# Attention on one core: every group written out, and the first group's projections over five PSUM banks in another order

**Profiler page.** How to read it: one execution, slowest core, us unless ns; L and a number is a source line. 1 busy time by engine, 2 the same in 40 slices (tenths; PEclk the granted TensorE clock), 3 DMA queues, 4 the chain that set the end, 5 groups by cost and what they waited for, 6 DMA issues and landing times. The chain is left out here.

```text
span 3422.6 us, 59142 instructions
## 1 busy us (share of the span) xinstructions
PE 2903.8 (85%) x18981; PEld 1567.9 (46%) x18981; DVE 1748.8 (51%) x4468; ACT 1302.8 (38%) x2731; POOL 946.9 (28%) x711
## 2 busy tenths in 40 slices
PE   4499543479999999999999999999999999554898
PEld 4377333134444444444444444444444444244576
DVE  5555363245555555555554555555555555325643
ACT  2255230124444434444444444444444444202343
POOL 3622110213314223042130421412314223004522
PEclk9999765579999999999999999999999999875899
DMA  5563321133141331423314224143141431444541
GB/s 195 168 174 80 113 97 56 52 110 98 53 110 50 110 93 50 115 63 91 102 40 121 81 67 106 39 117 97 53 111 41 119 94 49 120 169 155 175 115 19
DMA packets 178629, 330.92 MB, mean 97 GB/s; under 512 B 49997, under 2 KB 121225, under 8 KB 171687
## 3 DMA queue, kind: packets, MB, share of 16 engines
q1 hardware_dynamic: 154620, 296.42, 29.4%
q0 software_dynamic: 16768, 25.18, 3.4%
q10 hardware_dynamic: 6955, 5.64, 0.5%
HBM read 174.43 MB, written 65.25 MB: 70 GB/s over the span
## 5 line engine op out<-in xcount | busy, mean ns | idle before, releaser
L1870 ACT ACTIVATE a_prob<-a_psS 128x512 f32<-128x512 f32 (+3 forms) x1536 | 729.5, 490 | 842.9 <-PE a_psS L1955 644.9
L1699 DVE CUSTOM_DVE_ANT_0 a_psM<-a_psM,a_hide 128x128 f32<-128x128 f32 (+3 forms) x1040 | 506.7, 501 | 300.1 <-PE a_psM L1940 296.0
L1975 PE MATMUL a_psO<-a_prob,a_V 128*64 128x512 f32 (+3 forms) x3072 | 587.3, 499 | 0.0
L1702 DVE TENSOR_REDUCE a_parts<-a_psM 128x1 f32<-128x512 f32 x520 | 358.2, 689 | 156.7 <-PE a_psM L1940 150.1
L1435 POOL TENSOR_TENSOR a_o_val<-a_o_val,a_o_inv 128x1024 f32<-128x1024 f32 x48 | 111.5, 2352 | 632.5 <-DMA a_o_inv<-s_inverses 632.5
L1951 PE MATMUL a_psS<-a_Q,a_K 99*128 99x512 f16 (+3 forms) x768 | 255.2, 332 | 29.9 <-issue 10.7
L1975 PEld LDWEIGHTS a_psO<-a_prob,a_V 128*64 128x64 f32 x3072 | 181.2, 136 | 205.2 <-issue 158.8
L1951 PE MATMUL a_psS<-a_Q,a_KW 99*128 99x512 f16 (+3 forms) x768 | 255.6, 333 | 13.9 <-ACT a_prob L1870 7.7
L1940 PE MATMUL a_psM<-a_K,a_Q 96*128 96x512 f16 (+3 forms) x780 | 240.1, 332 | 17.6 <-DMA a_K<-s_kr 17.3
L1952 PE MATMUL a_psS<-a_Q,a_KW 96*128 96x512 f16 (+3 forms) x768 | 253.0, 329 | 0.0
L1952 PE MATMUL a_psS<-a_Q,a_K 96*128 96x512 f16 (+3 forms) x768 | 252.6, 329 | 0.0
(11 more groups left out here) (305 smaller groups left out, 4715.2 us busy)
## 6 DMA issues: line engine op xcount, KB each, us to landing
a_Q<-a_Qs SPq DMA_DIRECT2D x204, 128.0 KB, 2.7
a_KW<-a_Ws SPq DMA_DIRECT2D x204, 128.0 KB, 2.7
a_o_inv<-s_inverses SPq DMA_DIRECT2D x51, 512.0 KB
a_W<-s_wsplit SPq DMA_DIRECT2D x18, 1024.0 KB, 5.0
a_XB<-s_xt SPq DMA_DIRECT2D x18, 1024.0 KB, 6.8
a_K<-s_kr SPq DMA_DIRECT2D x68, 256.0 KB, 3.2
1w<-in_L_ffn_W SPq DMA_DIRECT2D x16, 1024.0 KB, 7.6
a_o_val<-a_o_raw SPq DMA_DIRECT2D x128, 128.0 KB
```

The lines of the kernel that those rows point to most:

```text
L1699: ins = dve.tensor_tensor_reduce(scored, scored, hide[:, BANK - w:BANK], 1.0, -3.0e38, ALU.add, ALU.max, parts[:, k, c, i:i + 1])
L1702: ins = dve.tensor_reduce(parts[:, k, c, i:i + 1], scored, AX, ALU.max)
L1870: act.activation(prob_of(p)[:, k, at - p % PROBS * P:end - p % PROBS * P], tile, ACT.Exp, scale=EXP_SCALE).then_inc(exp_done, 1)
L1975: last = pe.matmul(psO[64 * k:64 * k + 64, a:(c + 1) * BANK], V[:, k, j, p, :], prob_of(p)[:, k, a - p % PROBS * P:(c + 1) * BANK - p % PR ...
```

**Old kernel.**

- median of 3 runs: 3427.71 us (3425.41 to 3437.33)
- profiled execution: 3424.37 us, span 3422.6 us, mean granted TensorE clock 0.926
- TensorE matmul busy: 2903.8 us (85%)
- VectorE busy: 1748.8 us (51%)
- ScalarE busy: 1302.8 us (38%)
- GpSimd busy: 946.9 us (28%)

**Task.**

```python
nq  = _rms(x @ w_cq, g_qnorm);  ckv = _rms(x @ w_ckv, g_kvnorm)
q   = concat([nq @ w_dq_nope, _rope(nq @ w_dq_rope)])        # 32 + 64 per head
k1  = concat([ckv @ w_dk_nope, _rope(x @ w_krope / 16)]);  v1 = ckv @ w_dv
sel = x[top 64 tokens by x @ w_imp]
ks  = sel @ w_selk (last 64 of each head through _rope);   vs = sel @ w_selv
kw  = x @ w_wink   (last 64 of each head through _rope);   vw = x @ w_winv
a1, a2, a3 = attn(q, k1, v1, causal), attn(q, ks, vs), attn(q, kw, vw, causal)
out = (g0 * a1 + g1 * a2 + g2 * a3) @ w_proj                 # g: softmax gate per batch
```

**Modification.** The order `PROJECT` has the chosen keys last. The first group has an order of its own, `FIRST_PROJECT`, and its jobs take turns over five PSUM banks that stand idle there (`psG`, the two of `psS`, the two of `psO`); a job waits for the one five ahead of it. The loops over the batches on TensorE, VectorE, ScalarE and GpSimd become Python loops, so that all 16 groups are written out and wait on constants. SyncE keeps its loop. The diff, cut to its core:

```diff
--- before.py
+++ after.py
@@ -1127,8 +1127,12 @@
 
 
 PROJECT = ([("v", k, c) for k in range(2) for c in range(HB)] + [("chosen_v",)]
-           + [("plain", n, c) for n in ("k", "w", "q") for c in range(HB)] + [("chosen_k",)]
-           + [("turn", n, c, y) for n in ("q", "w") for c in range(HB) for y in range(2)])
+           + [("plain", n, c) for n in ("k", "w", "q") for c in range(HB)]
+           + [("turn", n, c, y) for n in ("q", "w") for c in range(HB) for y in range(2)] + [("chosen_k",)])
+FIRST_PROJECT = ([("turn", "q", c, y) for c in range(HB) for y in range(2)] + [("plain", "q", c) for c in range(HB)]
+                 + [("turn", "w", 0, y) for y in range(2)] + [("plain", "w", c) for c in range(HB)]
+                 + [("turn", "w", 1, y) for y in range(2)] + [("plain", "k", c) for c in range(HB)]
+                 + [("v", k, c) for k in range(2) for c in range(HB)] + [("chosen_v",), ("chosen_k",)])
 NEAR = PROJECT.index(("chosen_k",))
 SPLIT_JOBS = (("G", "plain"), ("G", "chosen_k"))
 
@@ -1136,6 +1140,7 @@
           + [(CHOSEN_KEYS, 0, 0)])
 NM = len(MAXIMA)
 RING, MAX_BANKS = 2, 3
+FIRST_BANKS = 1 + RING + HB
 PATIENCE = 0.05
 MAX_SPAN, ROW_AT = ((0.0, 0.7), (0.0, 0.7), (0.0, 0.7), (0.14, 0.78)), 0.86
 JOBS_SPAN = (0.16, 2.72)
@@ -1295,7 +1300,7 @@
 
 def first_plan():
 
-    return with_ropes(PROJECT, 1) + [("MAX", 0, n) for n in range(NM)] + [("MERGE", 0), ("MAXROW", 0)]
+    return with_ropes(FIRST_PROJECT, 1) + [("MAX", 0, n) for n in range(NM)] + [("MERGE", 0), ("MAXROW", 0)]
 
 
 def general_jobs(plan):
@@ -1415,6 +1420,11 @@
         def chosen_o_act(j):
 
             return acts[chosen_o_job(j) - 1]
+
+        def first_bank(q):
+
+            free = [psG[:, :]] + [psS[:, r, :] for r in range(RING)] + [psO[:, c * BANK:(c + 1) * BANK] for c in range(HB)]
+            return free[q % FIRST_BANKS if q < FJ - 1 else 0]
 
         def weights(at, rows, *dims):
 
@@ -1629,7 +1639,7 @@
                     t += 1
             for j in range(HG):
                 copy_values(j)
-            with pool.Fori(0, B) as batch_:
+            for batch_ in range(B):
                 for n in (batch_ * G + g for g in range(G)):
                     d = r = t = 0
                     for x in plan:
@@ -1652,19 +1662,19 @@
         def _(dve):
             dve.wait_ge(const_in, CONSTS)
 
-            def split_job(job, copied):
+            def split_job(job, copied, bank=psG):
 
                 dve.wait_ge(g_act, copied)
                 scale = QSC / (XSC * WSC)
                 if job[1] == "plain":
                     stage = {"q": Qs[:, 0], "w": Ws[:, 0], "k": Ks[:, :, :]}[job[2]]
                     cols = slice(job[3] * BANK, (job[3] + 1) * BANK)
-                    dve.scalar_tensor_tensor(stage[:, 1, cols], psG[:, :], scale, stage[:, 0, cols],
+                    dve.scalar_tensor_tensor(stage[:, 1, cols], bank[:, :], scale, stage[:, 0, cols],
                                              ALU.mult, ALU.subtract).then_inc(g_dve, 1)
                 else:
-                    turn(psG[:, KEEP:2 * KEEP], "chosen", 0, 0)
-                    turn(psG[:, 2 * KEEP:3 * KEEP], "chosen", 0, 1)
-                    dve.scalar_tensor_tensor(Cs[:, 0, 1, :], psG[:, 0:KEEP], scale, Cs[:, 0, 0, :],
+                    turn(bank[:, KEEP:2 * KEEP], "chosen", 0, 0)
+                    turn(bank[:, 2 * KEEP:3 * KEEP], "chosen", 0, 1)
+                    dve.scalar_tensor_tensor(Cs[:, 0, 1, :], bank[:, 0:KEEP], scale, Cs[:, 0, 0, :],
                                              ALU.mult, ALU.subtract).then_inc(g_dve, 1)
 
             def turn(half, name, c, y):
...
@@ -1730,15 +1740,15 @@
                     a += by_act(x)
                 if x[:2] in SPLIT_JOBS:
                     after(dve, roped, ropes_before("chosen", 0) if x[1] == "chosen_k" else 0)
-                    split_job(x, a)
+                    split_job(x, a, first_bank(q - 1))
                 if x[:2] == ("G", "turn"):
-                    turn_job(x, q, ropes_before(x[2], x[3]))
+                    turn_job(x, q, ropes_before(x[2], x[3]), first_bank(q - 1))
                 if x[0] == "MAX":
                     maxima_piece(0, done, x[2])
                     done += 1
                 if x[0] == "MERGE":
                     merge(done)
-            with dve.Fori(0, B) as batch_:
+            for batch_ in range(B):
                 for n in (batch_ * G + g for g in range(G)):
                     done = q = a = heads = 0
                     for x in plan:
@@ -1777,7 +1787,7 @@
         def _(act):
             act.wait_ge(const_in, CONSTS)
 
-            def copy_job(job, q, m, start):
+            def copy_job(job, q, m, start, bank=psG):
 
                 act.wait_ge(g_mm, q)
                 scale = 1.0 / (XSC * WSC)
...
@@ -1828,13 +1838,13 @@
                     q += 1
                     a += by_act(x)
                 if x[0] == "G" and by_act(x):
-                    copy_job(x, q, 0, True)
+                    copy_job(x, q, 0, True, first_bank(q - 1))
                 if x[0] == "JOIN":
                     join(r, x[1], x[2])
                     r += 1
                 if x[0] == "MAXROW":
                     max_row(q, a, 0, 0)
-            with act.Fori(0, B) as batch_:
+            for batch_ in range(B):
                 for n in (batch_ * G + g for g in range(G)):
                     q = a = r = u = heads = 0
                     for x in plan:
...
@@ -1978,13 +1988,14 @@
                 return last
 
             pe.wait_ge(w_in, 16 * 6)
-            a = d = done = 0
-            before = None
+            a = d = done = q = 0
+            before, ahead = None, []
             for x in first:
                 if x[0] == "G":
-                    if before is not None:
-                        bank_free(before, a, d)
-                    project(x)
+                    if q >= FIRST_BANKS:
+                        bank_free(*ahead[q - FIRST_BANKS])
+                    project(x, first_bank(q))
+                    q += 1
                 if x[0] == "MAX":
                     if x[2] == 0:
                         pe.wait_ge(slot_in[0], 16 * SLOT_DMAS)
@@ -1998,7 +2009,8 @@
                     a += by_act(x)
                     d += by_dve(x)
                     before = x
-            with pe.Fori(0, B) as batch_:
+                    ahead.append((x, a, d))
+            for batch_ in range(B):
                 for n in (batch_ * G + g for g in range(G)):
                     a = d = done = u = heads = 0
                     for x in plan:
```

More of the change, by code:

```diff
@@ L1678, in turn, with turn_job @@
                                                 ALU.mult, ALU.mult)
-            def turn_job(job, made, joined):
+            def turn_job(job, made, joined, bank=psG):
                 dve.wait_ge(g_mm, made)
@@ L1684, in turn_job @@
                     after(dve, roped, joined)
-                turn(psG[:, :], job[2], job[3], job[4]).then_inc(g_dve, 1)
+                turn(bank[:, :], job[2], job[3], job[4]).then_inc(g_dve, 1)
             def maxima_piece(turns, before, n):
@@ L1789, in copy_job @@
                     i = job[3] * (BANK // P)
-                    act.activation(Vs[:, job[2], i:i + BANK // P, :], psG[:, :].rearrange("p (i d) -> p i d", d=P),
+                    act.activation(Vs[:, job[2], i:i + BANK // P, :], bank[:, :].rearrange("p (i d) -> p i d", d=P),
                                    ACT.Copy, scale=scale).then_inc(g_act, 1)
                 elif kind == "chosen_v":
-                    act.activation(CVs[:, :], psG[:, 0:P], ACT.Copy, scale=scale).then_inc(g_act, 1)
+                    act.activation(CVs[:, :], bank[:, 0:P], ACT.Copy, scale=scale).then_inc(g_act, 1)
                 elif kind == "plain":
@@ L1799, in copy_job @@
                     stage = {"q": Qs[:, 0], "w": Ws[:, 0], "k": Ks[:, :, :]}[job[2]]
-                    act.activation(stage[:, 0, job[3] * BANK:(job[3] + 1) * BANK], psG[:, :], ACT.Copy,
+                    act.activation(stage[:, 0, job[3] * BANK:(job[3] + 1) * BANK], bank[:, :], ACT.Copy,
                                    scale=QSC * scale).then_inc(g_act, 1)
                 elif kind == "chosen_k":
-                    act.activation(Cs[:, 0, 0, :], psG[:, 0:KEEP], ACT.Copy, scale=QSC * scale).then_inc(g_act, 1)
+                    act.activation(Cs[:, 0, 0, :], bank[:, 0:KEEP], ACT.Copy, scale=QSC * scale).then_inc(g_act, 1)
             def join(count, name, c):
@@ L1883, in three, with project @@
                 return last
-            def project(job):
+            def project(job, bank=psG):
                 kind = job[1]
@@ L1890, in project @@
                         tile = slice(t * P, (t + 1) * P)
-                        out = psG[:, i * P:(i + 1) * P]
+                        out = bank[:, i * P:(i + 1) * P]
                         if job[2] == LATENT_KEYS:
@@ L1898, in project @@
                     for half in range(HB):
```

(10 more changed lines are left out.)

**Forecast.** TensorE was taken to set the pace in the attention groups, with time to be had only where it stops. 31 + 20 = 51 us, less a little for remaining stalls: 3427.7 - 49 = about 3379 us, range 3354 to 3400.

**Outcome.** The kernel now needs 1.2% less time.

The changed kernel took 3390.5 us (median of 4 runs, 3387.7 to 3391.9) against 3429.5 us for the kernel before on the same footing: ratio 0.9883, 95% interval 0.9863 to 0.9902, so 39 us less.

The account below looks back on a forecast made before the run.

Parts of the forecast that it names:

- The first group: First 20 projections: five banks and rotated halves first take 35 us, bounded by TensorE or GpSimd's rope chain; about 31 us less.
- The loop's returns: At three loop returns, TensorE's waits and the low clock behind them go when written out: 3 x (3.6 + 3.0) = 20 us.
- What written-out loops give beyond the returns: Inside the groups, constants replace register arithmetic; the prediction counted nothing for it.
- The order inside the groups: In the groups, order only moves chosen keys behind rotated halves; TensorE's work stays the same, so nothing was counted.
- The strongest way to slower: Next group's staging ends later, TensorE waits for slots in 16 groups, 4.5 us each: 72 us, about 3449 us; slower 0.02.

**Why the prediction was right in its time and wrong in two of its steps.**

The forecast was 3379 us (3354 to 3400), and 3390.5 us came. The main cause of the 39 us is the first group of projections: five banks and the rotated halves first start the slot copies 33.4 us behind the first projection in place of 65.6, and the first scores 33.0 us earlier. In the two traces, 34.9 us apart, 33.1 us lie ahead of the first head. Beside it stand two effects of nearly the same size that nearly cancel: written-out loops won about 35 us when made alone, and the new place of the chosen keys cost 31 us (the changed kernel with them back in front took 3359.6 us).

- **The first group, 31 us forecast, 32 to 33 measured: right.** The sum named TensorE at low clock (36 + 4 us) and GpSimd's rope chain (32 us) as the two bounds and took 35. It was the rope chain: TensorE's mean clock rose to 0.83, its busy time fell to 24.4 us, and the last rope's join ran at 647.8 to 650.0, 30 us in, with the small chosen rope and the first slot copy (at 653.0) behind it. The chain came to 33.4 us and not 32, as GpSimd waited 1.5 us for VectorE's products ahead of the third and the fourth rope. Banks alone left 41.5 us (ropes began 17 us in), order alone 58.5 us (each job still waited for the one before); both are needed.

```profile
647.83 2.13 POOL L1621 TENSOR_TENSOR a_Ws<-a_parts,a_Ws 128x1024 f16<-128x1024 f32 x1 [1.17 <-ACT a_Ws L1820]
```

- **The loop's returns, 3 x (3.6 + 3.0) = 20 us forecast: mechanism right, size a little high.** The waits and the stretches at low clock behind them went; the three heads there became shorter by 5.8, 5.1 and 5.0 us, 16 in all. The 3.0 us for the low clock was read behind the first return (9 us at 0.67) and taken for all three; behind the other two the same stretch ran at 0.81, which is 1.7 us each:

```profile
1841.00:1850.00 9.00, 7.58 (x40) 3.76 (x41) 3.15 (x13) 3.79 (x7) 0.00 (x0) 0.81 0.58 132
...
2401.00:2410.00 9.00, 8.28 (x46) 4.14 (x47) 3.49 (x14) 4.16 (x8) 0.00 (x0) 0.81 0.63 140
```

  The Trainium skill, page "Runtime: NRT & Kernel Launch", section "Instruction fetch mechanics", says that a taken branch to code outside the window being fetched stops the engine until that code is loaded; the 3.6 us with nothing released at each return agree, though no run here separates the code load from the rest of the return.
- **What written-out loops give beyond the returns, counted as nothing: wrong.** Loops written out alone took 3396.3 us against 3431.2, 35 us less, of which the returns are 16. In its trace about 14 us more came from the 16 groups, 0.9 us from each on average. The register arithmetic that went there (32 to 35 ns each, 1968 times on TensorE's sequencer at two lines, and on ScalarE's too) may be the cause; that was not tested apart. TensorE's waits for ScalarE's exponentials became 9 us shorter in all.
- **The order inside the groups, counted as nothing because TensorE's work stays the same: the step that failed.** TensorE's work did stay; what changed is what ScalarE meets first when GpSimd comes late from mixing. It was the chosen keys' join (two pieces of 0.32 us on GpSimd, 0.31 on ScalarE), it is now the query's (1.26 + 1.26, and 1.06). The exponentials behind it come 2.6 us later (1.9 + 0.75), and TensorE waits 1.1 to 2.1 us at one place in each of the 16 groups. These waits are not themselves the loss: with the chosen keys back in front TensorE was idle for as long in the 64 heads (59.4 us against 59.1), mostly in shorter pieces. What the long waits cost is the clock behind them. In nine of the groups it was 0.50 to 0.58 of full speed behind the wait, and there the second head took 37.9 to 43.2 us; in six, with waits of 1.1 to 1.2 us, it stayed at 1.00 and the head took 35.9 to 36.0. So the same matmuls kept TensorE busy for 2184.4 us in place of 2161.9. Order alone, on the kernel before, cost 19 us (3450.3 against 3431.2), again with idle time as it was (79.4 and 79.6 us) and busy time longer (2196.1 and 2166.5). With each join placed one projection later, the new order kept, the long wait went, the clock in the second heads was 1.00, and the kernel took 3353.8 us: it is the join's place in ScalarE's order that costs, not GpSimd's lateness as such.
- **The strongest way to slower was looked for at the wrong place.** It named the order, but had TensorE wait for the slots of the next group. Between 690 and 2900 us no wait for a slot copy shows, and those for the maxima's rows are 4.2 us in all.

So the time came out in the range because 15 us too little for the loops (20 forecast, 35 measured alone) stood against 19 to 31 us for the order that were not in the sum. That these two nearly cancelled was luck.

**What to carry to other kernels.**

When work is reordered in a static plan, TensorE's own load is not enough: go through each in-order engine and ask what it meets first behind its latest supplier, and what of TensorE's waits behind that. A join should be placed where its supplier is done; where it can't be, the small join cost less here than the large one when it stood first behind the long piece. Look at how long single waits of TensorE are, and not only at their sum. When a change has several parts, read them apart, stage by stage: here a net gain of 39 us hid a loss of 31 that one number in the plan takes back.

**What the hardware showed that was not expected.**

- In six groups TensorE waited 1.1 to 1.2 us, the clock stayed at 1.00, and the second head took 35.9 to 36.0 us. In nine it waited 1.5 to 2.1 us, the clock was 0.50 to 0.58 behind the wait, and the head took 37.9 to 43.2 us. In one it waited 2.0 us, the clock stayed at 1.00, and the head took 36.9 us. So waits of nearly the same length had different outcomes. In the head of 43.2 us the low clock lasted about 10 us:

```profile
1164.00:1174.00 10.00, 7.91 (x43) 2.81 (x41) 6.23 (x18) 2.83 (x6) 8.68 (x8) 0.97 0.30 93
1174.00:1184.00 10.00, 10.00 (x28) 3.24 (x26) 3.24 (x7) 1.79 (x3) 3.51 (x3) 0.52 0.00 0
```

- Idle time in one piece cost more than the same idle time in many: TensorE was idle for 59.1 us in the 64 heads of the changed kernel and for 59.4 us with the chosen keys back in front, and the heads took 2243.5 and 2221.3 us.
- Writing the loops out gave about 0.9 us of 139 in each group beside what the returns gave, with no matmul changed. Whether this is the register arithmetic ahead of the waits, no run separates.
